# Softmax sums of a convolution: wide matmuls in column groups and a fold, in place of short matmuls

## The edit

`weigh` now takes the 32-column matrix `pick[:, 0, :]` (16 columns of `same_head` and 16 of zeros) as stationary operand and `eT` as moving one, 512 columns wide, once for each of the four sets, each into its own 32 partitions of bank 7. ScalarE copies the bank to `sums_parts`. `fold_sums`, placed on TensorE behind the third of the eight additions, adds the four sets and brings tokens to partitions, by one matmul for each of the four tiles with the 16 columns of the new constant `fold`. VectorE makes that constant once. The copy is placed on ScalarE between the second and third tanh of the next group.

```diff
+                if step == 3:
+                    chain(eng.tensor_reduce(fold[:, :], ident[:, :].rearrange("p (g n) -> p n g", n=32), AX.X, ALU.add))
...
+            def copy_sums(i, q):
+
+                eng.wait_ge(s["sums_ready"], grp(i, q))
+                eng.wait_ge(s["norm_ready"], grp(i, q) - 1)
+                eng.activation(sums_parts[:, :], bank[7][:, :], ACT.Copy).then_inc(s["sums_copied"], 1)
...
                     v_rows(*row(g - 1))
                 if next_:
                     tanh(*row(g + 1), 1)
+                if now:
+                    copy_sums(*row(g))
+                if next_:
                     tanh(*row(g + 1), 2)
...
                 eng.wait_ge(s["ci_ready"], min(grp(i, q) + 1, grp(B - 1, GPB - 1)))
-                for j in range(GT):
-                    for g in range(4):
-                        mm = eng.matmul(bank[7][:, H * j:H * (j + 1)], eT[q % 2][:, g, P * j:P * (j + 1)],
-                                        same_head[:, :], start=(g == 0), stop=(g == 3))
+                for g in range(4):
+                    mm = eng.matmul(bank[7][32 * g:32 * (g + 1), :], pick[:, 0, :], eT[q % 2][:, g, :],
+                                    start=True, stop=True)
+                mm.then_inc(s["sums_ready"], 1)
+
+            def fold_sums(i, q):
+
+                eng.wait_ge(s["sums_copied"], grp(i, q))
+                for j in range(GT):
+                    mm = eng.matmul(bank[7][:, H * j:H * (j + 1)], sums_parts[:, P * j:P * (j + 1)], fold[:, 0:H],
+                                    start=True, stop=True)
                 mm.then_inc(s["norm_ready"], 1)
...
                     weigh(*row(g))
                     add(*row(g), 2)
+                    fold_sums(*row(g))
                 if next_:
                     logit(*row(g + 1), 2)
```

More of the change, by code:

```diff
@@ L84, in hybrid_block @@
         same_head = sb("same_head", [P, H])
+        fold = sb("fold", [P, 32])
+        sums_parts = sb("sums_parts", [P, GN])
         pick = sb("pick", [P, 2, 32])
@@ L231, in hybrid_block @@
             "gate_ready", "dyn_ready", "tanh_ready", "gated_ready", "energy_ready", "max_ready",
-            "sub_ready", "eT_ready", "exp_ready", "prod_ready", "prod_added", "norm_ready",
+            "sub_ready", "eT_ready", "exp_ready", "prod_ready", "prod_added", "sums_ready", "sums_copied", "norm_ready",
             "inv_ready", "inv_widened", "inv_spread", "inv_copied", "conv_ready", "v_out", "var_v", "rstd_v", "v_normed", "x_shifted")}
@@ L634, in _ @@
                  "xbT_copied", "silu_ready", "tanh_ready", "exp_ready",
-                 "xbT_high", "xf_copied", "z_ready", "v_normed", "attT_copied", "inv_widened", "inv_copied")
+                 "xbT_high", "xf_copied", "z_ready", "v_normed", "attT_copied", "sums_copied", "inv_widened", "inv_copied")
             def copy_rows(i, q):
@@ L1263, in _ @@
                  "xfT_ready", "logits_ready", "pos_ready", "xbT_ready", "g_ready", "u_ready", "y_ready",
-                 "zT_ready", "gate_ready", "dyn_ready", "energy_ready", "eT_ready", "prod_added", "norm_ready", "v_out",
+                 "zT_ready", "gate_ready", "dyn_ready", "energy_ready", "eT_ready", "prod_added", "sums_ready", "norm_ready", "v_out",
                  "attT_ready", "inv_spread")
```

## What the kernel has to compute

```python
ci = running_mean(x).split_heads()              # 16 heads of 8 channels
dyn, gate = split(ci @ W_pe + b_pe)             # 31 taps each, per token and head
energy = stt + sigmoid(gate) * dyn
w = softmax(energy, axis=-1)                    # over the 31 taps
for kk in range(31):
    out = out + w[:, :, kk:kk+1] * padded[:, kk:kk+l, :]
v = layernorm(out.merge_heads() @ W_fc.T + residual)
```

## The kernel as it stood

| | |
|---|---|
| median of 3 runs | 966.76 us (965.35 to 968.2) |
| the profiled execution's own time | 965.75 us |
| its span | 964.0 us |
| granted TensorE clock, mean | 0.882 of full speed |
| TensorE matmul busy | 786.7 us (82%) |
| VectorE busy | 602.8 us (63%) |
| ScalarE busy | 314.5 us (33%) |
| GpSimd busy | 561.2 us (58%) |

### One profiled run, no edit

The page is one execution under the profiler, slowest core; times in us unless marked ns, Lnnn a source line. Parts: engine busy times, 40 slices in busy tenths (PEclk is TensorE's granted clock), DMA queues, the critical chain, the costliest instruction groups (busy, mean ns, idle before and its releaser), DMA issues. The chain is left out here.

```text
span 964.0 us, 15897 instructions
## 1 busy us (share of the span) xinstructions
PE 786.7 (82%) x5360; PEld 615.1 (64%) x5360; DVE 602.8 (63%) x1469; ACT 314.5 (33%) x720; POOL 561.2 (58%) x471
## 2 busy tenths in 40 slices
PE   4878772598999998478988989989651799999995
PEld 3666551598999998234434435444221799999995
DVE  5476666358545543268899999999871245554442
ACT  2323211243444443122235133243122344444441
POOL 5045777167777776210344754655466267787875
PEclk9978555799999999689999998899775799999998
DMA  9994211232444442552245235145001234444432
GB/s 201 228 194 107 64 58 59 65 77 29 80 84 84 87 80 25 129 117 39 71 117 122 64 80 121 34 105 127 22 23 44 61 72 83 84 84 83 80 28 24
DMA packets 103378, 80.41 MB, mean 83 GB/s; under 512 B 16400, under 2 KB 86800, under 8 KB 103312
## 3 DMA queue, kind: packets, MB, share of 16 engines
q1 hardware_dynamic: 76176, 62.61, 27.4%
q0 software_dynamic: 27136, 16.96, 12.9%
HBM read 45.63 MB, written 35.98 MB: 85 GB/s over the span
## 5 line engine op out<-in xcount | busy, mean ns | idle before, releaser
L1381 PE MATMUL bank<-xbT_hi,w_lo 128*128 128x256 f32 x640 | 196.0, 306 | 7.3 <-DVE xbT_lo L1029 7.2
L510 POOL DMA_INDIRECT slots<-choice,scatter_at x128 | 153.6, 1200 | 70.8 <-issue 43.1
L1382 PE MATMUL bank<-xbT_lo,w_hi 128*128 128x256 f32 x640 | 182.5, 285 | 0.0
L1383 PE MATMUL bank<-xbT_hi,w_hi 128*128 128x256 f32 x640 | 182.4, 285 | 0.0
L1038 DVE TENSOR_TENSOR hid<-silu_g,bank 128x512 f32<-128x512 f32 x160 | 109.8, 686 | 91.7 <-PE bank L1383 80.2
L696 ACT ACTIVATE silu_g<-bank 128x512 f32<-128x512 f32 x160 | 94.3, 590 | 198.5 <-PE bank L1383 198.4
L548 POOL DMA_INDIRECT resid<-yb,send_at x80 | 126.1, 1576 | 54.0 <-DVE yb L1048 29.9
L1406 PE MATMUL bank<-w_sb,hid 128*128 128x128 f32 x1280 | 155.6, 275 | 0.0
L548 POOL DMA_INDIRECT out<-yb,send_at x80 | 125.1, 1564 | 51.7 <-DVE yb L1048 26.5
L1406 PEld LDWEIGHTS bank<-w_sb,hid 128*128 128x128 f32 x1280 | 149.8, 192 | 0.0
L1168 DVE TENSOR_TENSOR arena_w<-taps,arena 128x2048 f32<-128x2048 f32 x64 | 145.5, 2280 | 3.6 <-ACT arena L767 2.6
(11 more groups left out here) (177 smaller groups left out, 1195.1 us busy)
## 6 DMA issues: line engine op xcount, KB each, us to landing
taps<-ci_pad SPq DMA_DIRECT2D x56, 257.5 KB, 5.7
slots<-arena_w SPq DMA_DIRECT2D x16, 650.0 KB, 12.3
xb<-slots SPq DMA_DIRECT2D x16, 650.0 KB, 6.5
w_sb<-w12T SPq DMA_DIRECT2D x16, 512.0 KB, 3.7
w_sb<-w3T SPq DMA_DIRECT2D x16, 256.0 KB, 4.2
taps<-ci_pad SPq DMA_DIRECT2D x8, 257.0 KB, 8.2
resid<-X SPq DMA_DIRECT2D x8, 256.0 KB, 2.4
slots<-choice,scatter_at POOLq DMA_INDIRECT x128, 2.4
```

What stands on the lines that cost most here:

```text
L510: eng.indirect_dma_start(slots[r], bass.IndirectOffsetOnAxis(scatter_at[p][:, n:n + 1], 0), (xf, xf_twin)[n % TOPK][p][:, n // TOPK, :], None,
L1381: eng.matmul(to, ws[1], xs[0], start=True, stop=False)
L1382: eng.matmul(to, ws[0], xs[1], start=False, stop=False)
L1383: return eng.matmul(to, ws[0], xs[0], start=False, stop=True)
```

## Timing with the edit

The kernel needs nearly the same time, 0.4% less.

The changed kernel takes 964.60 us against 967.08 us of the kernel before (medians of 14 executions each); the measured ratio is 0.996, with a 95% interval of 0.9941 to 0.998 (the medians alone give 0.997). The executions of the changed kernel spread from 957.36 to 966.99 us.

What follows compares the result with a forecast made beforehand. VectorE was taken to bound the convolution stage, busy 248.99 of 270 us. Shorter waits in the first group and at the maxima were to give 3 us in all: 966.8 - 3 = 963.8, say 963.7 us; range 958.5 to 969.0.

Steps and rivals of the forecast that it cites:

- VectorE sets the pace, and most of TensorE's saving falls where it doesn't wait: Convolution stage: VectorE is busy 248.99 of 270 us; TensorE sheds about 13 us over eight groups, nearly all outside VectorE's waits.
- In a group like the third nothing is gained, as the fold waits for the copy: Group shown: copy ends at about 509.2, fold at about 510.3, where the old sums and addition ended (510.33); gain nothing.
- In the first group the reciprocal's 1.5 us and part of the next wait go: First group, with no v to normalize: VectorE's 1.5 us wait for the sums and part of its next wait go.
- A part of the maxima's 7.0 us goes, since TensorE comes sooner: Other groups: part of the maxima's 7.0 us of waits for the static-energy matmul behind the sums goes.
- The strongest way to a slower end, less clock while TensorE waits for the copy: Logits behind the fold run 1 us later in most groups, maxima wait: about 972 us; chance of slower 0.18.
- the 0.81 of that stretch: Granted TensorE clock in the stretch with the sums, before the change; cited as a sign that idling could lower it.

## Review

### Why the prediction was right in its time, and where its reason failed

The forecast was 963.7 us, in a range of 958.5 to 969.0, faster; the kernel took 964.60 us against 967.08 us. That it came so close is in part luck: the gain that was forecast in the first group was lost again at that group's end, and the gain in the later groups came by another way than was forecast.

**The main cause.** The convolution runs in eight groups of four tiles of 128 tokens. From its second group on it runs at VectorE's own pace, 36.1 to 37.0 us a group, when the logits of the next group's third and fourth tile run at full clock (37.5 us where the division waited 0.7 us for the last addition). VectorE's own work in groups two to seven hardly differs between the kernels (213.9 us before, 213.7 after); its waits do. The change took TensorE's work on the sums ahead of these logits from 3.64 to 2.12 us a group and thereby moved the stretches in which TensorE is granted half its clock. Before, they lay on the third tile's logits, behind the 16-column sums, in five of six groups (in one of the five they began within the sums, which took 4.55 us there), and cost VectorE 0.48 + 0.30 + 2.04 + 0.48 + 0.66 = 3.96 us of waits. Afterwards they lay on the fourth tile's logits in two groups, behind an idle wait of TensorE for a product, and cost 1.24 + 1.00 = 2.24 us. Groups two to seven together took 222.47 us instead of 224.28. The runs show that in these groups the place of these stretches decides, and not how much TensorE has to do. With three quarters of the old sums left out, so that TensorE is held least, the kernel took 968.0 us, no better than the kernel before (ratio 0.9972 to 1.0011), with five groups at half clock on the fourth logits and 229.07 us for the six. The same kernel with 24 wide matmul instructions per group added, whose results are thrown away, took 962.57 us, with no group at half clock there and 219.93 us. With the change kept and its wide products made three times over, TensorE was held 3.84 us, as long as by the old sums, and the kernel took 962.65 us.

**VectorE sets the pace, and most of TensorE's saving falls where it doesn't wait.** Right: TensorE's matmuls lost 14.5 us of busy time and the kernel 2.5 us; in groups two to seven VectorE was busy 213.7 of 222.47 us. The fold was estimated at 0.9 us and took 1.06; the wide sums at 1.07 took 1.06.

**In a group like the third nothing is gained, as the fold waits for the copy.** Right for that group, where the fold waited 1.41 us and the third tile's logits started 12.9 us into the group instead of 13.1. (The forecast's own terms give 509.2 + 0.9 = 510.1 us for the end of the fold, not 510.3; the measured 1.06 us for the fold makes up the difference.) But it did not hold in general: in the second, fourth, fifth and sixth groups these logits started at 11.4 to 11.5 us. Yet taking the copy and its wait out altogether gave 964.67 us, no gain that can be seen over the changed kernel (ratios to the kernel before of 0.9953 to 0.9992 against 0.9941 to 0.998).

**In the first group the reciprocal's 1.5 us and part of the next wait go.** In sum the waits went as said, though divided otherwise: the reciprocal's only from 1.46 to 0.83 us, the next one, a maximum's, from 0.85 to none. VectorE's eighth product started 31.5 us after the first instead of 33.1. But in the profiled execution the whole group took 40.91 us instead of 40.46, because its end ran at half clock: the running sums of a later group (L1488) took 4.51 us where they had taken 2.39. TensorE at that place, in the timeline of the kernel before and then in the changed kernel's:

```profile
456.39 2.39 PE L1475 MATMUL bank<-up_to,z 128*128 128x512 f32 x8 [1.27 <-issue]
```

```profile
453.24 1.94 PE L1550 MATMUL bank<-arena_w,pick 128*32 128x512 f32 x8
455.57 4.51 PE L1488 MATMUL bank<-up_to,z 128*128 128x512 f32 x8 [0.40 <-issue]
```

Up to the eighth product, how long the sums hold TensorE does count in this group: that product started 30.6 us after the first with a quarter of the short sums, 31.9 with half and 33.1 with all.

**A part of the maxima's 7.0 us goes, since TensorE comes sooner.** This step failed in its reason. It took all 7.0 us for waits behind the sums, but two of the eight, 1.34 us in the first group and 0.89 us in the seventh, are for the first tile's static-energy matmul, which TensorE runs ahead of the sums, and the change left them as they were. Behind the sums stood the other 4.8 us, and 2.2 us were left of them. The waits fell to 4.5 us in all, of the size expected, but not because time was shed: with three quarters of the short sums left out they were 10.9 us, and with 24 wide instructions per group added to that kernel 3.1 us. What failed is the premise that the maxima wait less because TensorE comes to them sooner; only the 0.85 us of the first group went in that way. What the maxima of groups two to seven waited for was, the 0.89 us aside, logits at half clock.

**The strongest way to a slower end, less clock while TensorE waits for the copy.** The clock did turn out to be the lever. But in the changed kernel only the third group's logits fell to half clock behind the wait for the copy, and no maximum waited for them; and the old sums had been worse on this count. The forecast saw the 0.81 of that stretch, weighed a further loss of clock against the change, and left out that the change could give back what the old sums lost. In the kernel with a quarter of the short sums TensorE was busy 2.56 and 2.26 us of two stretches of 4 us, and the clock went from 1.00 over 0.67 to 0.50 in the third. The Trainium skill (TensorE: Matmul & The Clock Gate, What's actually happening) says that activity releases the throttle and that the slow state is the default. That trace agrees.

**What stays open.** The profiled pair differs by 0.8 us and the medians by 2.5; the other executions left no trace, and a group may meet the half clock in one execution and miss it in the next (not shown). In the changed kernel the same idle wait of 1.74 us stood ahead of the fourth tile's logits in the second group, and they ran at full clock; why it met the half clock in the fourth group and not there stays open. In the pair the stretches differ so, in us: up to the first product +0.85 (before it VectorE waits 2.90 us for the first tile's logits instead of 1.11), the first group +0.45, groups two to seven -1.81, the last +0.33, from the last division to the end -0.62. Why the clock falls behind the 16-column products, where TensorE shows no idle time, stays open too. A kernel that delays TensorE without giving it work was not run.

### What to carry to other kernels

Where another engine sets the pace, cutting TensorE's work isn't always neutral: it makes TensorE wait, the half clock can follow, and the engine that waits for the next matmuls pays. Before pricing such a cut, mark in the trace which matmuls run at twice their usual duration, what TensorE did before each, and which of them another engine waits for; then ask where these stretches will lie after the cut. A test that costs little is to add TensorE work that is thrown away: if the kernel gets faster and its trace shows the half clock gone from the matmuls that others wait for, the clock was what cost the time.

### What the runs showed of the hardware

- Added TensorE work made a kernel faster: 24 wide instructions per group, 2.78 us, took it from 968.0 to 962.57 us (ratios to the kernel before of 0.9992 and 0.9948).
- The half clock came behind 3.64 us of 16-column products and one addition of 1.06 us, with no idle time of TensorE in between, in four of six groups, and within such products in a fifth. Behind 3.84 us of 512-column products in column groups (2.78 us) and the short fold (1.06 us) it came in none of six.
- Four 512-column products in four column groups, eight instructions that show 592 ns each, took 1.06 us together, and 24 of them 2.78 us. Eight 16-column instructions took the same 1.06 us.
